# A fused adaLN block on one core: the first chunk of each sequence without the products with the entry state, its first state by a copy

## The diff under test

At the units of a sequence's first group, TensorE's loop over chunks starts at chunk 1: the two matmuls (one for each head) of chunk 0's queries with `carry` are left out, and the flag that starts an accumulation moves to chunks 1 and 2. VectorE no longer clears `carry` at these units and no longer waits for that, and the first state is `U[0]`, copied out of PSUM, in place of decay x `carry` + `U[0]`.

```diff
-        ... entry_cleared = sem("entry_cleared"); ...
@@ TensorE, step
+                place_c = place_in_batch if u + 1 < PAIRS else (place_in_batch + 1) % GPB
...
-                    for ch in range(NCK):
+                    first = 1 if place_c == 0 else 0
+                    for ch in range(first, NCK):
...
-                                           state[rows[hd], :], start=(ch < 2), stop=False)
+                                           state[rows[hd], :], start=(ch < first + 2), stop=False)
@@ VectorE, chain
-                if place_b == 0:
-
-                    dve.memset(entry, 0.0).then_inc(entry_cleared, 1)
-                    dve.wait_ge(entry_cleared, Tb * (PAIRS // GPB) + pb + 1)
...
+                    if place_b == 0 and ch == 0:
+                        dve.tensor_copy(dst, U[0]).then_inc(state_step, 1)
+                        continue
                     dve.scalar_tensor_tensor(dst, src, lam_bc[nb][:, (ch + 1) * CK - 1:(ch + 1) * CK], U[ch],
                                              ALU.mult, ALU.add).then_inc(state_step, 1)
```

More of the change, by code:

```diff
@@ L242, in attention_phase @@
         kd_ready = sem("kd_ready")
-        u_ps = sem("u_ps"); eye_ready = sem("eye_ready"); entry_cleared = sem("entry_cleared"); state_step = sem("state_step")
+        u_ps = sem("u_ps"); eye_ready = sem("eye_ready"); state_step = sem("state_step")
         inter_ps = sem("inter_ps"); num_ps = sem("num_ps"); den_step = sem("den_step"); o_ready = sem("o_ready")
```

## The program it belongs to

```python
S0 = zeros((B, H, Dk, Dv)); z0 = zeros((B, H, Dk))
def step(carry, inp):
    S, z = carry
    S = a_t * S + k_t v_t^T
    z = a_t * z + k_t
    return (S, z), (q_t S) / (q_t z + eps)
```

## The kernel as it stood

| what | value |
|---|---|
| time, median of 3 runs | 3352.62 us (3346.16 to 3356.04) |
| time of the profiled execution | 3356.36 us |
| its span | 3354.6 us, 129353 instructions |
| granted TensorE clock, mean | 0.990 |
| VectorE busy | 2455.1 us (73%), 6681 instructions |
| ScalarE busy | 1812.7 us (54%) |
| GpSimd busy | 1437.3 us (43%) |

### Its profile

One profiled execution on the slowest core, in us unless ns is written; L12 is line 12 of the kernel. 1 busy time (PEld: TensorE's weight loads), 2 busy tenths in 40 slices (PEclk: granted clock), 3 DMA queues, 4 the chain that ended last, 5 costly groups with the idle time before them and its releaser, 6 DMA issues. The chain is left out here.

```text
span 3354.6 us, 129353 instructions
## 1 busy us (share of the span) xinstructions
PE 3235.5 (96%) x51114; PEld 2748.1 (82%) x51114; DVE 2455.1 (73%) x6681; ACT 1812.7 (54%) x4492; POOL 1437.3 (43%) x1117
## 2 busy tenths in 40 slices
PE   7999999999999999999999999999987999999999
PEld 5888888888888888888888888888875888878887
DVE  6777777777777776777777777777756788878786
ACT  5666666666666666666666666666642322222321
POOL 4444445545544444455455444444431222222222
PEclk9999999999999999999999999999997999999999
DMA  4222222222222222222222322222212111111110
GB/s 150 75 76 78 80 79 79 79 73 75 83 90 79 76 79 76 79 79 77 74 75 81 92 78 77 78 77 79 72 43 83 46 44 39 51 39 39 51 39 26
DMA packets 158613, 238.74 MB, mean 71 GB/s; under 512 B 30216, under 2 KB 82488, under 8 KB 157752
## 3 DMA queue, kind: packets, MB, share of 16 engines
q1 hardware_dynamic: 158008, 230.33, 21.9%
HBM read 194.58 MB, written 35.67 MB: 69 GB/s over the span
## 5 line engine op out<-in xcount | busy, mean ns | idle before, releaser
L447 POOL TENSOR_TENSOR qs_sb<-lam_bc,qk_sb 128x512 f32<-128x512 f32 x256 | 534.0, 2086 | 1081.5 <-DVE qk_sb L945 980.1
L554 ACT ACTIVATE kd_sb<-bank_scores,decay 128x64 f32<-128x64 f32 x2048 | 446.2, 329 | 288.5 <-PE bank_scores L820 278.8
L928 DVE SCALAR_TENSOR_TENSOR s_mid<-s_mid,lam_bc,bank_dense 128x65 f32<-128x65 f32 x1536 | 433.4, 282 | 55.1 <-DVE s_mid L928 0.3
L455 POOL TENSOR_TENSOR oT_lo<-oT,oT_hi 128x512 fp32r<-128x512 f32 x256 | 327.4, 1279 | 79.4 <-ACT oT_hi L531 79.1
L513 ACT ACTIVATE qk_sb<-bank 128x512 f32<-128x512 f32 x512 | 316.7, 619 | 54.0 <-PE bank L596 36.4
L1140 POOL TENSOR_TENSOR acc<-acc,gb 128x512 f32<-128x512 f32 x64 | 82.9, 1296 | 583.3 <-DVE acc L1312 559.8
L515 ACT ACTIVATE qk_sb<-qk_sb 128x512 f32<-128x512 f32 x512 | 323.3, 631 | 16.2
L980 DVE TENSOR_TENSOR p_sb<-bank_scores,decay 128x512 f32<-128x512 f32 x256 | 176.5, 689 | 206.7 <-ACT kd_sb L554 204.8
L594 PE MATMUL bank<-wv_hi,h_hi 128*128 128x256 f32 x1024 | 307.3, 300 | 7.1 <-DVE qk_sb L943 4.0
L951 DVE TENSOR_TENSOR_SCAN decay<-a_bc,eye 128x512 f32<-128x512 f32 x256 | 310.9, 1214 | 2.4 <-DMA a_bc<-rows_dram 2.4
L1312 DVE SCALAR_TENSOR_TENSOR acc<-bank,comb,acc 128x256 f32<-128x256 f32 x512 | 229.9, 475 | 107.5 <-ACT acc L1180 97.0
(11 more groups left out here) (198 smaller groups left out, 8605.5 us busy)
## 6 DMA issues: line engine op xcount, KB each, us to landing
a_bc<-rows_dram SPq DMA_DIRECT2D x512, 128.0 KB, 3.0
lam_bc<-rows_dram SPq DMA_DIRECT2D x512, 128.0 KB
x_in<-in_L_attn_x_dram SPq DMA_DIRECT2D x32, 512.0 KB, 5.6
x_res<-in_L_attn_x_dram SPq DMA_DIRECT2D x32, 512.0 KB, 4.0
x_dram<-x_res SPq DMA_DIRECT2D x32, 512.0 KB, 2.9
x<-x_dram SPq DMA_DIRECT2D x32, 512.0 KB, 3.3
out_dram<-x SPq DMA_DIRECT2D x32, 512.0 KB, 2.9
ew_raw<-in_L_ffn_expert_W_dram SPq DMA_DIRECT2D x8, 256.0 KB, 5.5
```

What stands on the lines that cost most here:

```text
L447: pool.tensor_tensor(qs_sb[:, na, :], lam_bc[na][:, :], q_sb, ALU.mult).then_inc(qs_ready, 1)
L455: pool.tensor_tensor(oT_lo[:, u, :], oT32[:, :], oT_hi[:, u, :].bitcast(F32), ALU.subtract).then_inc(oT_lo_ready, 1)
L554: ins = act.activation(kd_sb[:, t, hd * DH:(hd + 1) * DH], KTR[:, hd, t * CK:(t + 1) * CK], ACT.Copy, scale=decay[:, hd, t, CK - 1:CK])
L928: dve.scalar_tensor_tensor(dst, src, lam_bc[nb][:, (ch + 1) * CK - 1:(ch + 1) * CK], U[ch], ALU.mult, ALU.add).then_inc(state_step, 1)
```

## Timing with the edit

The kernel needs nearly the same time, 0.28% less.

| what | before | after |
|---|---|---|
| time, median of 14 runs each | 3352.6 us (3346.16 to 3356.04) | 3342.26 us (3335.05 to 3349.15) |
| time of the profiled execution | 3356.36 us | 3338.53 us |
| its span | 3354.6 us, 129353 instructions | 3336.8 us, 128741 instructions |
| granted TensorE clock, mean | 0.990 | 0.991 |

The ratio is 0.9972, with a 95% interval of 0.9964 to 0.9979, so the kernel became 9.4 us faster by this ratio (7.0 to 12.1; the medians lie 10.3 us apart). The two profiled executions lie 18 us apart, which is more than the medians do. One trace must therefore not be subtracted from the other as a whole. What the traces are good for is the length of single steps, which repeat.

The account below looks back on a forecast made before the run. TensorE, busy for 96% of the span, was taken as the bound. Matmuls left out save 4.1 us (about 0.12%) in 64 units, VectorE's savings next to nothing, giving 3349 us, range 3341 to 3356.

Parts of the forecast that it names:

- TensorE is the bound, and each of the 64 units loses about 0.06 us: Products with the entering states: TensorE busy 96%; four of 32 records go, 0.064 us a unit, 4.1 us in 64 units.
- The forecast's second working: Same block of products: the first two chunks take 1035.93 to 1036.05, and half of that is 0.06 us too.
- All of TensorE's saving stays: Remaining chunks still alternate between output row halves, so overlap should stay; nothing is added to TensorE; 4.1 us saved.
- What VectorE loses lies off the path and brings next to nothing: Clearing, handover and multiply-add against copy: some 0.2 us in 64 units, 10 to 15 us of VectorE, off the path.
- The copy is not longer than the multiply-add: VectorE's first state: a copy was estimated as not longer than the multiply-add of 0.28 us.
- The way to a slower kernel, by longer waits for the decay row: Decay-row wait 0.8 us more in 23 groups: about 18 us longer less 4, some 3367 us; slower by over 0.3%: 0.05.

## Afterwards

### Why the prediction was right on the side and too small in size

The whole change made the kernel 9.4 us faster (7.0 to 12.1), from 3352.6 to 3342.3 us. The forecast was 4 us, 3349 us. The time fell into its range of 3341 to 3356 near the lower end; it was the width of the range that held, for the sum has less than half of the gain.

**TensorE is the bound, and each of the 64 units loses about 0.06 us: held.** The forecast took the block's 0.51 us, divided it by its 32 records and counted four. Read record by record, the block starts them in sets of four, one for each 64x64 tile. The second set starts 0.108 us after the first, the others 0.058 us apart. Leaving out two matmuls takes away one set of four records; the half sets that an odd number of chunks leaves over are filled by the next block. The forecast's second working, that the first two chunks take 0.12 us, half of which is 0.06, misread the lines and agreed by luck: 0.12 us is where the second record of chunk 1 starts, and the third chunk starts 0.166 us after the first. With these matmuls left out and nothing else changed the kernel was 5.0 us faster (2.0 to 8.0), and the undisturbed steps of a first group went from 7.72 to 7.67 us. The steps of the trace account for only 2.4 of these 5.0 us (8 x 0.30), which the interval allows. The Trainium skill's page "TensorE: Matmul & The Clock Gate", section "The mechanism", has matmuls in different tiles run side by side and start a few ns apart. The trace agrees: the records of a set start about 7 ns apart.

**All of TensorE's saving stays: missed, by a little.** In the step of a group that VectorE paces, TensorE arrives earlier and waits longer. With the matmuls alone left out, that step was not shorter (9.50 us against 9.36), and a first group became 0.30 us shorter, where eight times the 0.05 us of an undisturbed step would be 0.4.

**What VectorE loses lies off the path and brings next to nothing: this is the step that failed.** With the clearing left out and the first state copied, but all matmuls in place (VectorE's part alone), the kernel was 6.7 us faster (3.7 to 9.7). That is as much as the matmuls left out are worth, within the intervals. The forecast judged from VectorE's share of busy time and from one unit in which the states are ready four microseconds before they are read. It looked at who reads the states, but the instructions behind the chain in VectorE's queue mattered more, and they do so twice in a group.

First, the chain is followed by the scan `lam_row`, for which TensorE waits. In that stretch VectorE has no gap. The clearing, its handover and the longer first link cost 0.29 us there (3.87 us from one scan to the next, 3.58 after), and TensorE's wait fell from 0.76 to 0.49 us in the group shown. The forecast had this very wait among its rows, 12.9 us in total, and used it only as a risk of growing, not as something that a shorter chain would pay off.

Second, a step earlier the chain is followed by `a_tok`, for which ScalarE waits; then come ScalarE's `kd_sb`, VectorE's `p_sb` and the key tile `qk_sb`, and TensorE's first value product needs that tile. From the chain's last link to the key tile it is 4.30 us with and without the change, so a chain that ends earlier brings the tile earlier by as much. In the group shown the product started 0.69 us after the transposes before and 0.51 after. The list of waits hardly shows this one (1.0 us in 2 waits before), since the transposes are taken to last until just before it.

Both waits lie in the same step of TensorE. With VectorE's part alone the stretch before its first key matmul went from 5.42 to 5.16 us and the stretch with the scan from 2.43 to 2.12, and the whole step from 9.36 to 8.84; with both parts it was 8.95.

**The copy is not longer than the multiply-add: held.** It takes 0.20 us against 0.28 for the first link in the units shown. The Trainium skill's page "VectorE: DVE Perf Modes", section "Why PSUM operands drop a tier", lets an fp32 operand in PSUM run only at the base rate. The trace agrees so far that the copy is not half as long as the multiply-add.

**The way to a slower kernel, by longer waits for the decay row: did not come.** That wait became shorter in the first groups (0.76 to 0.49 us in the group shown).

The main cause, then: the gain has two sources that add. One is a set of matmuls less in 64 units (5.0 us alone), which the forecast had. The other is VectorE's shorter chain, in the one step of eight that VectorE paces (6.7 us alone), which it had put at nearly zero. Of a first group the steps of the traces give 0.30 us to the one and 0.63 to the other; 0.52 of the 0.63 lie in that step.

That the scan is not the only way was shown by moving it ahead of half of the chain. The wait for it vanished, but it then waited for ScalarE's `a_row` (it starts 0.10 us after that ends), TensorE stopped for `o_sb` behind the rest of the chain, and only 3.4 us (0.3 to 6.4) were gained of the 19 us by which that step of all groups lay above its shortest. Taking VectorE's part to that kernel brought a further 4.3 us in the medians. There the stretch from the first key matmul on stayed at 3.47 us, and the one before it went from 5.44 to 5.17: the way over the key tile alone.

Not settled: the steps of the traces account for 7.4 of the 9.4 us, and single steps vary by 0.3 us between executions, so the split between the parts is known to some 3 us only. In the first step of a group the dense matmuls start 118.6 or 117.3 ns apart, which makes 0.09 us of a group. The quicker pace came in 5 of 30 groups before and in 18 with VectorE's part alone, mostly in groups in which VectorE's work is the same, so about 1 us of the 6.7 is not the shorter chain. With the whole change it came in 9. What decides it was not tested.

### What to carry to other kernels

An engine that is busy for 73% can still pace one step in eight. Before its work is called free, look at what stands behind the changed instruction in the same queue, whether a wait of the bounding engine, however small, names something from there, and whether a third engine waits for it and hands the delay on. A distance that stays the same from kernel to kernel, as the 4.30 us here, shows such a way even where no wait is listed. Where four small tiles work side by side, count matmuls in sets. If a wait is attacked by moving the piece it names, read next what that piece itself waits for and what its engine issues behind it, for the wait may only go there.

### What the runs showed of the hardware

Each fp32 matmul of 64x64 stands twice in the records, and the second record can start after the first records of later matmuls: the first two of the next block start at 1030.37 us, the last two of this block at 1030.42. The Trainium skill's page "TensorE: Matmul & The Clock Gate", section "The mechanism", states that matmuls start and end strictly in program order. The first records of these matmuls keep to it; taken record by record the trace shows it otherwise. An odd number of chunks therefore costs no half set here.

A wait that the profile puts down to "issue" can be one for another engine. In the kernel with the scan moved it names "issue" for 24 waits of up to 0.4 us of the products with the entering states; that these start 0.79 us after the start of `o_sb` in 24 groups on end tells whose the waits are.
